# Layer 0's last two tiles of each chunk multiplied in high and low parts, with memory taken from layer 1's raw weights

## Chip, cores and metric

The kernel runs on one core of one Trainium2 chip. The metric is the device time of one execution in microseconds (us); times of several runs are given as their median. TensorE multiplies, VectorE and GpSimd work element by element, ScalarE applies activations and copies, SyncE issues transfers.

## What is computed

Three layers of compressed interactions. `x` is 512 x 40 x 16 (batch b, field m, feature d), each weight matrix has 128 rows.

```python
prev = x
for w, b in ((w0, b0), (w1, b1), (w2, b2)):
    h = prev.shape[1]                       # 40, 64, 64
    wr = w.reshape(128, h, 40)
    out = relu(einsum('bhd,bmd,ohm->bod', prev, x, wr) + b[None, :, None])
    prev = out[:, :64]
    direct.append(out[:, 64:])
y = concatenate(direct, axis=1).sum(-1) @ wl.T      # 512 x 1
```

## The kernel before

The 512 x 16 columns (b, d) are cut into 16 chunks of 512. For each chunk a layer is a row of matrix multiplications over tiles: a tile has up to 128 rows, each the product of one row of `prev` and one field row, and 512 columns. VectorE makes the products (`product0`, `product1`, `product2`), TensorE multiplies them with the weights into one PSUM accumulator for each layer (`sums0`, `sums1`, `sums2`), ScalarE adds bias and relu and writes the next layer's operands (`side_a`, `side_b`) and the rows that go to the output (`direct`), VectorE sums those over d (`sum01`, `sum2`).

Layer 0 uses the symmetry of x with x: 7 tiles of 120 rows for a chunk, made in 4 pieces of 2, 2, 2 and 1 tiles. Its operands are `own` (copied by ScalarE to PSUM, `own_to_psum`) and `shifted`. It is multiplied in float32 (L593). Layer 1 has 20 tiles of 128 rows, made and multiplied in 10 splits of 2 tiles. Splits 0 to 4 are side 0 (ready when `side_a` of layer 0 is), 5 to 9 side 1. A split's float32 product `z1` is cut into a high part in float32r by ScalarE (`high_part`, L436) and a low part, `z1 - z1_hi`, by GpSimd (`low_part`, L419). TensorE then makes three passes for each tile, high x high, low weights x high and high weights x low (L622 to L624), where a float32 multiplication stands otherwise. Products and parts lie in rings of 4 slots (`RING1`): the high part of split n overwrites that of split n - 4 and waits until TensorE has multiplied it (`z1_used`); the low part likewise. The splits that the table `WHOLE` names (all of chunk 0, the first four of chunk 1, two of the last chunk) are multiplied in float32 with `w1_raw` (L620). Layer 2 has the same 20 tiles, in 4 pieces, and only 64 of the 128 outputs: 80 short float32 multiplications (L643).

The order is written out by hand as a list for each engine and turn. In turn c TensorE does layer 2 of chunk c - 1, splits 0 to 4 of chunk c + 1, layer 0 of chunk c + 2, splits 5 to 9 of chunk c + 1. VectorE's and ScalarE's lists for a turn are in the functions `turn`. GpSimd has one list: `w1_lo`, then the low parts by number. SyncE issues the loads in the order they are needed, each behind a wait for the step that frees its memory. Across engines everything is ordered by semaphores, and a wait holds back what is behind it on the same engine. The wait that this text speaks of most:

```python
act.wait_ge(z1_made, n + 1)
if n >= RING1:
    act.wait_ge(z1_used, n - RING1 + 1)
nc.scalar.copy(z1_hi[:, n % RING1, :], z1[:, n % RING1, :])
```

In the profile names lose their numbers: `z` stands for z0, z1 and z2, `z_hi` for z1_hi and `acc` for the three accumulators.

Of the kernel before, what the change touches and what calls it, by code (L numbers as in the profile page):

```python
# [20 lines left out]
STARTS = M + SPT - 1  # L21
PAIR = 2
PAIRS = (T0 + PAIR - 1) // PAIR


T1 = M // 2
G = 4
# [32 lines left out]
def cin_kernel(nc, xs, xf, w0a, w0b, w1, w2, bias, wl, out):  # L60
# [7 lines left out]
    with ctx:  # L68
# [9 lines left out]
        w0_sb = sb("w0_sb", [P0, T0 * O])  # L78
        w1_hi = sb("w1_hi", [128, T1 * O], fp32r)
        w1_lo = sb("w1_lo", [128, T1 * O], fp32r)  # L80
        w1_raw = sb("w1_raw", [128, T1 * O])
        w2_sb = sb("w2_sb", [128, T1 * H])
        bias_sb = sb("bias_sb", [128, 3])
        wl_sb = sb("wl_sb", [128, 6])

        own = sb("own", [P0, CHUNK])
        shifted = sb("shifted", [P0, T0 * CHUNK])
# [15 lines left out]

        w0b_raw = z2[0:P0, 0:T0 * O]

# [21 lines left out]
        shifted_here = [sem(f"shifted_here{k}") for k in range(PAIRS)]  # L127
        fields_here = [[sem(f"fields{h}_{i}_here") for i in range(PART_RINGS[h])] for h in range(2)]
        z0_made = sem("z0_made")
        z0_used = sem("z0_used")  # L130
# [18 lines left out]
        def pair(k):  # L149

            return PAIR * k, min(PAIR * (k + 1), T0)

# [32 lines left out]
        def load_weights(eng, dst, src, width, here, part, r):  # L185

            columns = (((0, 0, G, G), (G, 4 * G, 2, 2)), ((PARTS[1][0], 2 * G, G, G),))[part]
            rows = ((32, 0), (32, 96)) if r == 0 else ((64, 32),)
            for at, first, step, n in columns:
                for pair_of in range(2):  # L190
                    for i, (count, row) in enumerate(rows):
                        p = H * pair_of + Q * i
                        col = (first + step * pair_of) * width
                        eng.dma_start(dst[p:p + count, (r * TX + at) * width:(r * TX + at + n) * width],  # L194
                                      bass.AP(src.tensor, src.offset + row * T1 * width + col,
                                              [[T1 * width, count], [1, n * width]])).then_inc(here, 16)

        def weight_loads(part, r):
# [3 lines left out]
        def _(sp):  # L202
# [39 lines left out]
            for k in range(PAIRS):  # L242
                load_shifted(0, k)
            load_weights(sp, w1_raw, w1, O, w1_here[0][0], 0, 0)
            load_fields(0, 0)
            load_weights(sp, w1_raw, w1, O, w1_here[0][1], 0, 1)
            load_weights(sp, w1_raw, w1, O, w1_here[1][0], 1, 0)
            load_fields(0, 1)
            load_weights(sp, w1_raw, w1, O, w1_here[1][1], 1, 1)
            load_own(1)  # L250
# [27 lines left out]
        def _(dve):  # L278
# [64 lines left out]
            def turn(c):  # L343
# [39 lines left out]
                p2(3)  # L383
# [28 lines left out]
        def _(pool):  # L412
            def low_part(n):

                pool.wait_ge(z1_hi_made, parted(n))
                if n >= RING1:
# [4 lines left out]

            pool.wait_ge(w1_hi_made, 1)
            nc.gpsimd.tensor_tensor(w1_lo[:, :], w1_raw[:, :], w1_hi[:, :].bitcast(fp32),  # L423
                                    ALU.subtract).then_inc(w1_lo_made, 1)
            for n in range(SPLITS * CHUNKS):
                if not whole(n):
                    low_part(n)

        @block.scalar
        def _(act):  # L430
            def high_part(n):

                act.wait_ge(z1_made, n + 1)
                if n >= RING1:
                    act.wait_ge(z1_used, n - RING1 + 1)
                nc.scalar.copy(z1_hi[:, n % RING1, :], z1[:, n % RING1, :]).then_inc(z1_hi_made, 1)  # L436

            def own_to_psum(q):
# [77 lines left out]
            def turn(c):  # L516
# [8 lines left out]
                hi(c + 1, 2)  # L525
                if inner:
                    direct1(c)
                    side_b1(c, 0)
# [12 lines left out]
                if c + 3 < CHUNKS:  # L541
                    own_to_psum(c + 3)
                if c + 2 < CHUNKS:
                    side_a0(c + 2)
                hi(c + 1, 9)
                if c + 2 < CHUNKS:
                    direct0(c + 2)
                    side_b0(c + 2, 0)
                    hi(c + 2, 0)
                    side_b0(c + 2, 1)  # L550
                    hi(c + 2, 1)
                    side_b0(c + 2, 2)
                    side_b0(c + 2, 3)
# [15 lines left out]
            act.wait_ge(small_here, 64)  # L569
            evacuate0(0)  # L570
            for h in range(2):
                for r in range(2):
                    act.wait_ge(w1_here[h][r], 16 * weight_loads(h, r))
            own_to_psum(1)
            nc.scalar.copy(w1_hi[:, :], w1_raw[:, :]).then_inc(w1_hi_made, 1)  # L575
            evacuate1(0)
# [6 lines left out]
        def _(pe):  # L583
            def sums0(q, k):
# [13 lines left out]
            def sums1(q, s):  # L598
# [9 lines left out]
                if whole(n):  # L608
                    pe.wait_ge(z1_made, n + 1)
                else:  # L610
                    if parted(n) == 1:
                        pe.wait_ge(w1_lo_made, 1)
                    pe.wait_ge(z1_lo_made, parted(n))
                for t in range(SPLIT):
                    at = slice(t * CHUNK, (t + 1) * CHUNK)
                    j = r * TX + t0 + t
                    of = slice(j * O, (j + 1) * O)
                    first, end = s == 0 and t == 0, s == SPLITS - 1 and t == SPLIT - 1
                    if whole(n):
                        last = nc.tensor.matmul(acc1[:, :], w1_raw[:, of], z1[:, slot, at], start=first, stop=end)  # L620
                        continue
                    nc.tensor.matmul(acc1[:, :], w1_hi[:, of], z1_hi[:, slot, at], start=first, stop=False)  # L622
                    nc.tensor.matmul(acc1[:, :], w1_hi[:, of], z1_lo[:, slot, at], start=False, stop=False)  # L623
                    last = nc.tensor.matmul(acc1[:, :], w1_lo[:, of], z1_hi[:, slot, at], start=False, stop=end)  # L624
                last.then_inc(z1_used, 1)

            def sums2(q, g):
# [11 lines left out]
                for t in range(a, b):  # L639
                    j = r * TX + t  # L640
                    for h in range(2):
                        at = j * CHUNK + h * HALF
                        last = nc.tensor.matmul(acc[H * h:H * (h + 1), :], w2_sb[:, j * H:(j + 1) * H],  # L643
                                                z2[:, at:at + HALF], start=g == 0 and t == a,
# [95 lines left out]
```

## Time and profile before

| | |
|---|---|
| median of 3 runs | 503.26 us (502.67 to 505.16) |
| profiled execution | 501.84 us, its span 500.0 us |
| TensorE busy | 481.5 us, 96% |
| VectorE busy | 442.6 us, 89% |
| GpSimd busy | 347.0 us, 69% |
| ScalarE busy | 314.0 us, 63% |
| granted TensorE clock, mean | 0.997 of full |

The span is the time between the first and the last instruction in the profile; the rest of the execution's time lies around it. Busy shares are means over the whole span, start and end included. PE is TensorE, PEld its weight loads, DVE VectorE, ACT ScalarE, POOL GpSimd, SP SyncE. Busy times of matmuls overlap each other, so what TensorE needs for a row of them is read from starts.

### The profile page before, as it was taken

How to read it: one execution, taken by the hardware profiler on the slowest of the kernel's cores; microseconds unless marked ns; L12 is line 12 of the kernel's file. 1: busy time of each engine (PE TensorE's matmuls, PEld its weight loads, DVE VectorE, ACT ScalarE, POOL GpSimd, SP SyncE). 2: the span in 40 equal slices, each digit the busy share in tenths (PEclk: the TensorE clock that was granted, in tenths of full speed). 3: DMA queues.
4: the chain of work that ended last, by engine and by line, in shares of the span. 5: the costliest groups of instructions: out<-in, count | busy, mean ns of one | idle time of the engine just before them, and what ended most of it. 6: DMA issues, size and time to landing. Idle time of an engine off the chain costs nothing.

```text
span 500.0 us, 6726 instructions
## 1 busy us (share of the span) xinstructions
PE 481.5 (96%) x2462; PEld 311.0 (62%) x2462; DVE 442.6 (89%) x328; ACT 314.0 (63%) x402; POOL 347.0 (69%) x149
## 2 busy tenths in 40 slices
PE   6799789999999999999999999999999999999998
PEld 2243345677676667667666766766676776766764
DVE  1396999999999999999999999999999899997874
ACT  1234558596676859667675957767594866758340
POOL 0003377887969888796979878796987879698600
PEclk9899999999999999999999999999999999999999
DMA  8999885563636365453646556364555535051000
GB/s 201 242 252 255 212 244 184 162 197 106 201 111 210 120 186 183 131 193 99 218 109 172 184 153 191 97 219 118 158 173 172 189 106 172 0 169 44 0 1 0
DMA packets 24668, 76.67 MB, mean 153 GB/s; under 512 B 4347, under 2 KB 6332, under 8 KB 22588
## 3 DMA queue, kind: packets, MB, share of 16 engines
q1 hardware_dynamic: 23108, 75.38, 51.3%
q10 hardware_dynamic: 1528, 0.87, 0.8%
q8 instruction: 19, 0.31, 0.3%
q14 instruction: 13, 0.11, 0.1%
HBM read 76.23 MB, written 0.00 MB: 152 GB/s over the span
## 4 chain that ended last, share of the span: by engine, by line
PE 86%; issue 4%; SPq 3%; POOL 2%; ACT 2%; DMA 2%; DVE 1%; DVEq 0%; POOLq 0%; ACTq 0%
PE acc L643 26%; PE acc L593 17%; PE acc L622 13%; PE acc L624 13%; PE acc L623 12%; PE acc L620 4%; POOL z_lo L419 2%; DMA fields<-xf 2%; SPq L218 1%; ACT z_hi L436 1%; SPq L194 1%; ACT prev L454 1%; DVE z L296 0%; SPq L209 0%; ACT prev L447 0%
## 5 line engine op out<-in xcount | busy, mean ns | idle before, releaser
L419 POOL TENSOR_TENSOR z_lo<-z,z_hi 128x1024 fp32r<-128x1024 f32 x144 | 341.2, 2393 | 92.5 <-ACT z_hi L436 92.1
L296 DVE TENSOR_TENSOR z<-prev,fields 128x1024 f32<-128x1024 f32 (+2 forms) x224 | 366.2, 1674 | 37.1 <-ACT prev L448 15.3
L436 ACT CAST z_hi<-z 128x1024 fp32r<-128x1024 f32 x144 | 151.0, 1048 | 76.1 <-PE acc L624 43.0
L643 PE MATMUL acc<-z,w_sb 128*64 128x256 f32 x1280 | 141.5, 381 | 0.0
L622 PE MATMUL acc<-z_hi,w_hi 128*128 128x512 f32 x288 | 121.7, 423 | 4.2 <-POOL z_lo L419 3.6
L643 PEld LDWEIGHTS acc<-z,w_sb 128*64 128x64 f32 x1280 | 90.7, 137 | 49.3 <-issue 5.4
L624 PE MATMUL acc<-z_hi,w_lo 128*128 128x512 f32 x288 | 113.5, 394 | 0.0
L623 PE MATMUL acc<-z_lo,w_hi 128*128 128x512 f32 x288 | 113.0, 392 | 0.0
L593 PE MATMUL acc<-z,w_sb 120*128 120x512 f32 x224 | 100.8, 601 | 6.1 <-DVE z L287 6.1
L454 ACT ACTIVATE prev<-acc,bias_sb 32x512 f32<-32x512 f32 x128 | 82.5, 644 | 2.5
L593 PEld LDWEIGHTS acc<-z,w_sb 120*128 120x128 f32 x224 | 42.8, 192 | 56.0 <-issue 54.9
L622 PEld LDWEIGHTS acc<-z_hi,w_hi 128*128 128x128 f32 x288 | 54.3, 188 | 27.3 <-POOL z_lo L419 9.0
L287 DVE TENSOR_TENSOR z<-own_ps,shifted 120x1024 f32<-120x1024 f32 x64 | 68.0, 1082 | 3.6 <-DMA shifted<-xs 3.5
L447 ACT ACTIVATE prev<-acc,bias_sb 64x512 f32<-64x512 f32 x32 | 20.7, 648 | 78.1 <-PE acc L593 66.8
L623 PEld LDWEIGHTS acc<-z_lo,w_hi 128*128 128x128 f32 x288 | 54.3, 189 | 14.4 <-issue 3.6
L624 PEld LDWEIGHTS acc<-z_hi,w_lo 128*128 128x128 f32 x288 | 54.2, 188 | 12.2
L620 PE MATMUL acc<-z,w_raw 128*128 128x512 f32 x64 | 28.3, 595 | 4.5 <-DVE z L296 4.5
L423 POOL TENSOR_TENSOR w_lo<-w_raw,w_hi 128x2560 fp32r<-128x2560 f32 x1 | 5.6, 5622 | 36.2 <-ACT w_hi L575 36.2
L620 PEld LDWEIGHTS acc<-z,w_raw 128*128 128x128 f32 x64 | 12.0, 190 | 19.6 <-issue 19.4
L461 ACT ACTIVATE direct<-acc,bias_sb 64x512 f32<-64x512 f32 x32 | 21.9, 684 | 0.8
L448 ACT ACTIVATE prev<-acc,bias_sb 64x512 f32<-64x512 f32 x32 | 20.9, 652 | 0.4
L513 ACT ACTIVATE direct<-acc,bias_sb 128x256 f32<-128x256 f32 x16 | 7.5, 469 | 12.3 <-PE acc L643 12.3
(33 smaller groups left out, 51.4 us busy)
## 6 DMA issues: line engine op xcount, KB each, us to landing
shifted<-xs SPq DMA_DIRECT2D x48, 384.0 KB
fields<-xf SPq DMA_DIRECT2D x32, 512.0 KB, 5.4
fields<-xf SPq DMA_DIRECT2D x16, 1024.0 KB, 5.3
fields<-xf SPq DMA_DIRECT2D x32, 256.0 KB, 6.7
shifted<-xs SPq DMA_DIRECT2D x48, 96.0 KB
own<-xs SPq DMA_DIRECT2D x16, 192.0 KB
shifted<-xs SPq DMA_DIRECT2D x16, 192.0 KB
own<-xs SPq DMA_DIRECT2D x16, 48.0 KB
```

The source lines that it names most:

```text
L287: nc.vector.tensor_tensor(z0[:, a * CHUNK:b * CHUNK].rearrange("p (t n) -> p t n", n=CHUNK), own_ps[:, None, :].to_broadcast([P0, b - a, C ...
L296: return nc.vector.tensor_tensor(z.rearrange("p (t n) -> p t n", n=CHUNK), prev[:, None, :].to_broadcast([128, b - a, CHUNK]), slot[:, at ...
L419: nc.gpsimd.tensor_tensor(z1_lo[:, slot, :], z1[:, slot, :], z1_hi[:, slot, :].bitcast(fp32), ALU.subtract).then_inc(z1_lo_made, 1)
L436: nc.scalar.copy(z1_hi[:, n % RING1, :], z1[:, n % RING1, :]).then_inc(z1_hi_made, 1)
L454: last = nc.scalar.activation(prev[1][Q * quadrant:Q * (quadrant + 1), :], acc[src:src + Q, :], RELU, bias=bias_sb[src:src + Q, layer:laye ...
L461: nc.scalar.activation(direct01[H * layer:H * (layer + 1), :], acc[H:O, :], RELU, bias=bias_sb[H:O, layer:layer + 1]).then_inc(direct_out, 1)
L593: last = nc.tensor.matmul(acc0[:, :], w0_sb[:, t * O:(t + 1) * O], z0[:, t * CHUNK:(t + 1) * CHUNK], start=t == 0, stop=t == T0 - 1)
L620: last = nc.tensor.matmul(acc1[:, :], w1_raw[:, of], z1[:, slot, at], start=first, stop=end)
L622: nc.tensor.matmul(acc1[:, :], w1_hi[:, of], z1_hi[:, slot, at], start=first, stop=False)
L623: nc.tensor.matmul(acc1[:, :], w1_hi[:, of], z1_lo[:, slot, at], start=False, stop=False)
L624: last = nc.tensor.matmul(acc1[:, :], w1_lo[:, of], z1_hi[:, slot, at], start=False, stop=end)
L643: last = nc.tensor.matmul(acc[H * h:H * (h + 1), :], w2_sb[:, j * H:(j + 1) * H], z2[:, at:at + HALF], start=g == 0 and t == a, stop=g == ...
```

## The change

- For chunks 2 to 15 the last two tiles of layer 0 are multiplied in three passes of high and low parts. ScalarE casts the high part (`high_part0`, behind split 4's), GpSimd makes the low part (`low_part0`, between the low parts of splits 4 and 5), and TensorE waits for it in `sums0`. The weights of these tiles are cut once at the start (`w0_hi`, `w0_lo`).
- Layer 0's pieces are 2, 2, 1 and 2 tiles, so that the last piece is the parted one.
- `w1_raw` has no memory of its own: it lies in `z2`, where layer 2's pieces 2 and 3 go. Piece 2 of chunk 0 therefore waits for both subtractions of `w1_lo` and for the last whole split of chunk 1. For the last chunk's two whole splits SyncE loads the weights of side 1 again, into `shifted`, after layer 0's last product.
- The arrays `w1_hi`, `w1_lo` and `w2_sb` are cut into two by `PARTS`, and `w1_hi` and `w1_lo` are made in two steps.
- VectorE makes layer 0's four products one after another near the start of a turn, and layer 2's piece 2 ahead of splits 8 and 9. ScalarE copies `own` ahead of split 8's high part, makes split 9's high part ahead of layer 0's side A, and `direct1` behind the first quarter of side B.

```diff
-PAIR = 2
-PAIRS = (T0 + PAIR - 1) // PAIR
+PAIR_TILES = ((0, 2), (2, 4), (4, 5), (5, 7))
+PAIRS = len(PAIR_TILES)
+PARTED0 = 2
+PART0 = PAIR_TILES[-1]
...
-        w1_raw = sb("w1_raw", [128, T1 * O])
...
+        z0_hi = sb("z0_hi", [P0, (PART0[1] - PART0[0]) * CHUNK], fp32r)
+        z0_lo = sb("z0_lo", [P0, (PART0[1] - PART0[0]) * CHUNK], fp32r)
...
+        w1_raw = (z2[:, PARTS[1][0] * CHUNK:][:, 0:2 * PARTS[1][0] * O],
+                  z2[:, (TX + PARTS[1][0]) * CHUNK:][:, 0:2 * (TX - PARTS[1][0]) * O])
+        w1_again = (shifted[:, 0:2 * PARTS[1][0] * O],
+                    shifted[:, 2 * PARTS[1][0] * O:T1 * O])
...
+                if c + 3 == CHUNKS:
+                    sp.wait_ge(z0_made, PAIRS * CHUNKS)
+                    for h in range(2):
+                        load_weights(sp, w1_again[h], w1, O, w1_again_here, h, 1)
...
                 if n >= PIECES:
                     dve.wait_ge(z2_used, n - PIECES + 1)
+                elif g >= 2:
+                    dve.wait_ge(w1_lo_made, 2)
+                    dve.wait_ge(z1_used, 1 + max(n for n in range(2 * SPLITS) if whole(n)))
...
                 p1(2)
+                if c == 0:
+                    p1(3)
+                    p1(4)
+                for k in range(PAIRS):
+                    p0(k)
                 if c > 0:
-                    p0(0)
-                    p0(1)
-                p1(3)
-                p1(4)
-                if c == 0:
-                    p0(0)
-                    p0(1)
+                    p1(3)
+                    p1(4)
                 p2(0)
                 p1(5)
-                p0(2)
                 p2(1)
-                p0(3)
                 p1(6)
                 p1(7)
-                if c < CHUNKS:
+                if c == LAST:
+                    sum01(c)
+                if c > 0:
+                    p2(2)
+                if c >= 1:
+                    sum2(c - 1)
+                if c < LAST:
                     sum01(c)
                 p1(8)
                 p1(9)
-                if c >= 1:
-                    sum2(c - 1)
-                p2(2)
+                if c == 0:
+                    p2(2)
                 p2(3)
...
+            def low_part0(q):
+
+                pool.wait_ge(z0_hi_made, q - PARTED0 + 1)
+                if q > PARTED0:
+                    pool.wait_ge(z0_used, PAIRS * q)
+                nc.gpsimd.tensor_tensor(z0_lo[:, :], z0[:, PART0[0] * CHUNK:PART0[1] * CHUNK],
+                                        z0_hi[:, :].bitcast(fp32), ALU.subtract).then_inc(z0_lo_made, 1)
...
-            for n in range(SPLITS * CHUNKS):
-                if not whole(n):
-                    low_part(n)
...
+            for q in range(CHUNKS):
+                for s in range(SPLITS):
+                    if s == SIDE and PARTED0 <= q + 1 < CHUNKS:
+                        low_part0(q + 1)
+                    if not whole(SPLITS * q + s):
+                        low_part(SPLITS * q + s)
...
                 hi(c + 1, 4)
+                if PARTED0 <= c + 2 < CHUNKS:
+                    high_part0(c + 2)
                 hi(c + 1, 5)
...
-                hi(c + 1, 8)
                 if c + 3 < CHUNKS:
                     own_to_psum(c + 3)
+                hi(c + 1, 8)
+                hi(c + 1, 9)
                 if c + 2 < CHUNKS:
                     side_a0(c + 2)
-                hi(c + 1, 9)
-                if c + 2 < CHUNKS:
                     direct0(c + 2)
...
+                if q >= PARTED0 and (a, b) == PART0:
+                    pe.wait_ge(w0_lo_made, 1)
+                    pe.wait_ge(z0_lo_made, q - PARTED0 + 1)
+                    for t in range(b - a):
+                        at, of = slice(t * CHUNK, (t + 1) * CHUNK), slice(t * O, (t + 1) * O)
+                        nc.tensor.matmul(acc0[:, :], w0_hi[:, of], z0_hi[:, at], start=False, stop=False)
+                        nc.tensor.matmul(acc0[:, :], w0_hi[:, of], z0_lo[:, at], start=False, stop=False)
+                        last = nc.tensor.matmul(acc0[:, :], w0_lo[:, of], z0_hi[:, at],
+                                                start=False, stop=a + t == T0 - 1)
```

GpSimd's whole list before, from the entry of its block on. `z_lo<-z,z_hi 128x1024` is a split's low part.

```order
L411 UNCONDITIONAL_BRANCH [waits barrier_Pool_Activation_PE_DVE_SP_gather]
L423 ISA
L423 TENSOR_TENSOR w_lo<-w_raw,w_hi 128x2560 [waits w1_hi_made]
L419 TENSOR_TENSOR z_lo<-z,z_hi 128x1024 [waits z1_used,z1_hi_made] x144
L68 UNCONDITIONAL_BRANCH
```

And with the change, up to the end of chunk 3's splits 0 to 4 (of the ten in a row, five are splits 5 to 9 of one chunk, and five splits 0 to 4 of the next):

```order
L466 TENSOR_TENSOR w_lo<-z,w_hi 128x1536 [waits w1_hi_made]
L466 TENSOR_TENSOR w_lo<-z,w_hi 128x1024 [waits w1_hi_made]
L469 TENSOR_TENSOR w_lo<-w_sb,w_hi 120x256 [waits w0_hi_made]
L453 TENSOR_TENSOR z_lo<-z,z_hi 128x1024 [waits z1_used,z1_hi_made]
L461 TENSOR_TENSOR z_lo<-z,z_hi 120x1024 [waits z0_hi_made]
L453 TENSOR_TENSOR z_lo<-z,z_hi 128x1024 [waits z1_used,z1_hi_made] x10
L461 TENSOR_TENSOR z_lo<-z,z_hi 120x1024 [waits z0_used,z0_hi_made]
L453 TENSOR_TENSOR z_lo<-z,z_hi 128x1024 [waits z1_used,z1_hi_made] x10
```

One 120x1024 step has come in behind each chunk's split 4, 14 in all.

ScalarE before, in turn 2 from the high part of split 2 to side A of layer 0 (`z1_hi<-z1` is a split's high part):

```order
L436 CAST z1_hi<-z1 128x1024 [waits z1_used,z1_made]
L461 ACTIVATE direct01<-acc1,bias_sb 64x512 [waits feat01_done]
L454 ACTIVATE prev1_1<-acc1,bias_sb 32x512 [waits z2_made]
L454 ACTIVATE prev1_1<-acc1,bias_sb 32x512
L436 CAST z1_hi<-z1 128x1024 [waits z1_used,z1_made]
L454 ACTIVATE prev1_1<-acc1,bias_sb 32x512 x2
L436 CAST z1_hi<-z1 128x1024 [waits z1_used,z1_made] x2
L513 ACTIVATE direct2<-acc2,bias_sb 128x256 [waits feat2_done,z2_used]
L436 CAST z1_hi<-z1 128x1024 [waits z1_used,z1_made] x3
L443 COPY own_ps<-own 120x512 [waits z0_made,own_here]
L447 ACTIVATE prev0_0<-acc0,bias_sb 64x512 [waits z1_made,z0_used]
```

And with the change, in the same turn from the high part of split 3 on:

```order
L485 CAST z1_hi<-z1 128x1024 [waits z1_used,z1_made]
L510 ACTIVATE prev1_1<-acc1,bias_sb 32x512 x2
L485 CAST z1_hi<-z1 128x1024 [waits z1_used,z1_made]
L492 CAST z0_hi<-z0 120x1024 [waits z0_used,z0_made]
L485 CAST z1_hi<-z1 128x1024 [waits z1_used,z1_made]
L569 ACTIVATE direct2<-acc2,bias_sb 128x256 [waits feat2_done,z2_used]
L485 CAST z1_hi<-z1 128x1024 [waits z1_used,z1_made] x2
L499 COPY own_ps<-own 120x512 [waits z0_made,own_here]
L485 CAST z1_hi<-z1 128x1024 [waits z1_used,z1_made] x2
L503 ACTIVATE prev0_0<-acc0,bias_sb 64x512 [waits z1_made,z0_used]
```

The cast of layer 0's high part stands between splits 4 and 5, and split 9's high part has moved ahead of layer 0's side A.

VectorE with the change, in turn 2 from product 2 of layer 1 to its product 9. Before, the third and fourth layer-0 product stood behind product 5 and behind layer 2's second piece (`z2`, 128x3072), and both sums ahead of its third piece (128x2048).

```order
L324 TENSOR_TENSOR z1<-prev0_0,fields0_1 128x1024 [waits z1_lo_made,fields0_1_here] x2
L315 TENSOR_TENSOR z0<-own_ps,shifted 120x1024 [waits z0_used,shifted_here0,own_in_psum]
L315 TENSOR_TENSOR z0<-own_ps,shifted 120x1024 [waits z0_used,shifted_here1]
L315 TENSOR_TENSOR z0<-own_ps,shifted 120x512 [waits z0_used,shifted_here2]
L315 TENSOR_TENSOR z0<-own_ps,shifted 120x1024 [waits z0_used,shifted_here3]
L324 TENSOR_TENSOR z1<-prev0_0,fields1_1 128x1024 [waits z1_lo_made,fields1_1_here] x2
L324 TENSOR_TENSOR z2<-prev1_0,fields0_0 128x3072 [waits z2_used,prev1_0_made]
L324 TENSOR_TENSOR z1<-prev0_1,fields0_1 128x1024 [waits z1_lo_made,prev0_1_made]
L324 TENSOR_TENSOR z2<-prev1_1,fields0_0 128x3072 [waits z2_used,prev1_1_made]
L324 TENSOR_TENSOR z1<-prev0_1,fields0_1 128x1024 [waits z1_lo_made] x2
L324 TENSOR_TENSOR z2<-prev1_0,fields1_0 128x2048 [waits z2_used]
```

All four layer-0 products now stand in one row ahead of products 3 and 4.

## Rows read from the trace of the kernel before

**Rows 1.** The page, part 1: busy time, share of span, instructions.

```profile
PE 481.5 (96%) x2462; PEld 311.0 (62%) x2462; DVE 442.6 (89%) x328; ACT 314.0 (63%) x402; POOL 347.0 (69%) x149
```

**Rows 2.** The page, part 4: shares of the chain that ended last.

```profile
PE 86%; issue 4%; SPq 3%; POOL 2%; ACT 2%; DMA 2%; DVE 1%; DVEq 0%; POOLq 0%; ACTq 0%
```

**Rows 3.** The chain that ended last, in order: start us, us, what.

```profile
14.25 10.18 DMA fields<-xf
...
107.69 8.79 PE acc L643 x80
...
222.96 8.78 PE acc L643 x80
...
238.84 6.01 PE acc L593 x14
...
453.49 8.78 PE acc L643 x80
```

**Rows 4.** Table of stages: bounds, length, busy time (instructions) by engine, clock, DMA.

```profile
60.00:78.00 18.00, 15.37 (x50) 9.04 (x50) 16.73 (x13) 9.18 (x12) 11.82 (x6) 1.00 0.83 247
222.90:251.70 28.80, 28.80 (x157) 19.58 (x156) 27.34 (x21) 20.40 (x27) 23.62 (x11) 1.00 0.52 160
```

**Rows 5.** Timeline of TensorE in turn 6: start us, us, instruction, [idle before].

```profile
222.89 8.86 PE L643 MATMUL acc<-z,w_sb 128*64 128x256 f32 x80
...
231.67 0.51 PE L622 MATMUL acc<-z_hi,w_hi 128*128 128x512 f32 x1
...
238.68 6.17 PE L593 MATMUL acc<-z,w_sb 120*128 120x512 f32 x14
...
250.18 0.39 PE L622 MATMUL acc<-z_hi,w_hi 128*128 128x512 f32 x1
...
251.32 0.40 PE L624 MATMUL acc<-z_hi,w_lo 128*128 128x512 f32 x1
251.65 1.73 PE L643 MATMUL acc<-z,w_sb 128*64 128x256 f32 x13
```

**Rows 6.** Timeline of GpSimd in turn 6: splits 4 to 8, then 9, 0, 1.

```profile
234.57 11.77 POOL L419 TENSOR_TENSOR z_lo<-z,z_hi 128x1024 fp32r<-128x1024 f32 x5 [2.79 <-ACT z_hi L436]
247.44 7.18 POOL L419 TENSOR_TENSOR z_lo<-z,z_hi 128x1024 fp32r<-128x1024 f32 x3 [1.10 <-ACT z_hi L436]
```

**Rows 7.** Timeline of ScalarE in turn 6: split 4's high part, layer 0's side A.

```profile
233.44 1.06 ACT L436 CAST z_hi<-z 128x1024 fp32r<-128x1024 f32 x1 [2.77 <-PE acc L624]
...
244.89 0.65 ACT L447 ACTIVATE prev<-acc,bias_sb 64x512 f32<-64x512 f32 x1 [3.91 <-PE acc L593]
```

**Rows 8.** GpSimd's line L419: ns min/median/max of all low parts.

```profile
L419 POOL TENSOR_TENSOR z_lo<-z,z_hi x144: 2352/2388/2441, 57.6 to 473.5; 128x1024 fp32r<-128x1024 f32 x144
```

**Rows 9.** Timeline of GpSimd in turn 0: low parts of splits 6 to 9.

```profile
67.12 9.45 POOL L419 TENSOR_TENSOR z_lo<-z,z_hi 128x1024 fp32r<-128x1024 f32 x4 [3.75 <-ACT z_hi L436]
```

**Rows 10.** Timeline of TensorE in turns 0 and 1: first and last multiplication of split 6, split 0.

```profile
69.57 0.50 PE L622 MATMUL acc<-z_hi,w_hi 128*128 128x512 f32 x1 [0.46 <-POOL z_lo L419]
...
70.83 0.40 PE L624 MATMUL acc<-z_hi,w_lo 128*128 128x512 f32 x1
...
87.67 0.50 PE L622 MATMUL acc<-z_hi,w_hi 128*128 128x512 f32 x1 [0.60 <-ACT prev L454]
```

**Rows 11.** Timeline of VectorE in turn 6.

```profile
230.22 1.22 DVE L287 TENSOR_TENSOR z<-own_ps,shifted 120x1024 f32<-120x1024 f32 x1
231.36 3.35 DVE L296 TENSOR_TENSOR z<-prev,fields 128x3072 f32<-128x3072 f32 x1
234.62 0.68 DVE L287 TENSOR_TENSOR z<-own_ps,shifted 120x512 f32<-120x512 f32 x1
...
237.48 0.68 DVE L332 TENSOR_REDUCE feat<-direct 128x32 f32<-128x512 f32 x1
...
240.84 4.48 DVE L296 TENSOR_TENSOR z<-prev,fields 128x2048 f32<-128x2048 f32 x2
```

More of the change, by code:

```diff
@@ L128, in cin_kernel @@
         fields_here = [[sem(f"fields{h}_{i}_here") for i in range(PART_RINGS[h])] for h in range(2)]
+        w1_again_here = sem("w1_again_here")
+        w0_hi_made = sem("w0_hi_made")
+        w0_lo_made = sem("w0_lo_made")
+        z0_hi_made = sem("z0_hi_made")
+        z0_lo_made = sem("z0_lo_made")
         z0_made = sem("z0_made")
@@ L185, in load_weights @@
         def load_weights(eng, dst, src, width, here, part, r):
-            columns = (((0, 0, G, G), (G, 4 * G, 2, 2)), ((PARTS[1][0], 2 * G, G, G),))[part]
+            a, b = PARTS[part]
+            columns = (((0, 0, G, G), (G, 4 * G, 2, 2)), ((0, 2 * G, G, G),))[part]
             rows = ((32, 0), (32, 96)) if r == 0 else ((64, 32),)
@@ L193, in load_weights, with weight_tile @@
                         col = (first + step * pair_of) * width
-                        eng.dma_start(dst[p:p + count, (r * TX + at) * width:(r * TX + at + n) * width],
+                        to = (r * (b - a) + at) * width
+                        eng.dma_start(dst[p:p + count, to:to + n * width],
                                       bass.AP(src.tensor, src.offset + row * T1 * width + col,
                                               [[T1 * width, count], [1, n * width]])).then_inc(here, 16)
+        def weight_tile(part, r, t):
+            a, b = PARTS[part]
+            return r * (b - a) + t - a
         def weight_loads(part, r):
@@ L420, in low_part @@
                                         ALU.subtract).then_inc(z1_lo_made, 1)
-            pool.wait_ge(w1_hi_made, 1)
-            nc.gpsimd.tensor_tensor(w1_lo[:, :], w1_raw[:, :], w1_hi[:, :].bitcast(fp32),
-                                    ALU.subtract).then_inc(w1_lo_made, 1)
-            for n in range(SPLITS * CHUNKS):
-                if not whole(n):
-                    low_part(n)
+            def low_part0(q):
[4 more added lines that the diff above has]
+                                        z0_hi[:, :].bitcast(fp32), ALU.subtract).then_inc(z0_lo_made, 1)
+            for h in range(2):
+                pool.wait_ge(w1_hi_made, h + 1)
+                nc.gpsimd.tensor_tensor(w1_lo[h][:, :], w1_raw[h], w1_hi[h][:, :].bitcast(fp32),
+                                        ALU.subtract).then_inc(w1_lo_made, 1)
+            pool.wait_ge(w0_hi_made, 1)
+            nc.gpsimd.tensor_tensor(w0_lo[:, :], w0_sb[:, PART0[0] * O:PART0[1] * O], w0_hi[:, :].bitcast(fp32),
+                                    ALU.subtract).then_inc(w0_lo_made, 1)
+            for q in range(CHUNKS):
[4 more added lines that the diff above has]
+                        low_part(SPLITS * q + s)
         @block.scalar
@@ L591, in sums0 @@
                 pe.wait_ge(z0_made, PAIRS * q + k + 1)
+                if q >= PARTED0 and (a, b) == PART0:
[7 more added lines that the diff above has]
+                                                start=False, stop=a + t == T0 - 1)
+                    last.then_inc(z0_used, 1)
+                    return
                 for t in range(a, b):
@@ L608, in sums1 @@
                 if whole(n):
+                    if q == LAST:
+                        pe.wait_ge(w1_again_here, 16 * sum(weight_loads(h, 1) for h in range(2)))
+                    raw = w1_raw if q < LAST else w1_again
                     pe.wait_ge(z1_made, n + 1)
@@ L619, in sums1 @@
                     if whole(n):
-                        last = nc.tensor.matmul(acc1[:, :], w1_raw[:, of], z1[:, slot, at], start=first, stop=end)
+                        last = nc.tensor.matmul(acc1[:, :], raw[h][:, of], z1[:, slot, at], start=first, stop=end)
                         continue
-                    nc.tensor.matmul(acc1[:, :], w1_hi[:, of], z1_hi[:, slot, at], start=first, stop=False)
-                    nc.tensor.matmul(acc1[:, :], w1_hi[:, of], z1_lo[:, slot, at], start=False, stop=False)
-                    last = nc.tensor.matmul(acc1[:, :], w1_lo[:, of], z1_hi[:, slot, at], start=False, stop=end)
+                    nc.tensor.matmul(acc1[:, :], w1_hi[h][:, of], z1_hi[:, slot, at], start=first, stop=False)
+                    nc.tensor.matmul(acc1[:, :], w1_hi[h][:, of], z1_lo[:, slot, at], start=False, stop=False)
+                    last = nc.tensor.matmul(acc1[:, :], w1_lo[h][:, of], z1_hi[:, slot, at], start=False, stop=end)
                 last.then_inc(z1_used, 1)
@@ L639, in sums2 @@
                 for t in range(a, b):
[L640 removed]
+                    j = weight_tile(g // 2, r, t)
                     for h in range(2):
[L642 to L643 removed]
+                        at = (r * TX + t) * CHUNK + h * HALF
+                        last = nc.tensor.matmul(acc[H * h:H * (h + 1), :], w2_sb[g // 2][:, j * H:(j + 1) * H],
                                                 z2[:, at:at + HALF], start=g == 0 and t == a,
```

42 lines of the change are left out of this document (26 added, 16 removed).

## The prediction

> **What bounds the kernel now.** I read the page's busy table first [rows 1]: TensorE is busy for 96% of the span, VectorE 89%, GpSimd 69%, ScalarE 63%. The chain that ended last [rows 2] is 86% TensorE. In order of time [rows 3] that chain has the layer-2 block of 80 multiplications (L643, 8.78 us) at 107.69 us for turn 2 and at 453.49 us for turn 14. The 12 turns between take 345.8 us, so a turn is 28.82 us, and inside one TensorE never waits: the table of stages [rows 4] has it busy for 28.80 of 28.80 us in turn 6, with VectorE at 27.34, ScalarE at 20.40 and GpSimd at 23.62 us. So there is room for 5.2 us on GpSimd as a mean over the turn. The question is where in the turn that room lies.
>
> I take turn 6, which starts with L643 at 222.89 us, as the model, and write times from there. On TensorE [rows 5] the five splits of side 0 begin at 8.78, behind layer 2, and run to 15.79, layer 0's seven tiles follow, then splits 5 to 9; split 9 begins at 27.29 (250.18), and the next turn at 28.76 (251.65). On GpSimd [rows 6] the low parts of splits 4 to 8 run without a gap from 11.68 (234.57) for 11.77 us, 2.354 us each. Before them GpSimd stands idle for 2.79 us, released by ScalarE's high part. ScalarE [rows 7] in turn had waited 2.77 us for TensorE: the high part of split 4 writes the ring's slot of split 0, and may start only when split 0 has been multiplied (10.55). Thus the low parts of split 4 and all later ones in the turn **cannot start before split 0 is multiplied**, whatever room GpSimd has earlier. Now that costs nothing: six low parts fit, split 9's ends at 26.93 (its start, 247.44, plus one pitch), 0.36 us before TensorE wants it.
>
> **The change, part by part.**
>
> (a) Multiplications. Seven fp32 tiles take 6.01 us [rows 3] (238.84, L593), 0.859 us each; a pass on high or low parts takes 0.23 us (250.18 to 251.32 is five of them) [rows 5], three of them 0.69 us. Two tiles save 0.34 us per chunk, for the 14 chunks from 2 on. Taken alone this makes a turn 28.48 us. The passes have 120 rows in place of 128; the columns, 512, are the same, and I take the same time.
>
> (b) One more GpSimd step per turn, 120x1024, which stands between the low parts of splits 4 and 5, and so on the wrong side of the wait above. Its price is in no row. The nearest is 128x1024, 2.354 us back to back; the bound from below is that price scaled by 120/128, 2.21 us; from above the longest single one, 2.44 us [rows 8]. I take 2.354, the same number of elements in each partition.
> The Trainium skill (GPSIMD Engine Reference, Specifications) says that core k owns partitions 16k to 16k+15, so 120 partitions still use all eight cores and the step is no shorter; by that rule the turn below stands, by the scaled price it would be 0.15 us shorter.
>
> Now the sum for a turn. Split 4's low part starts at 11.68 as before, since layer 2's block and split 0 are untouched. Then seven steps instead of five plus one: low 4, the new one, low 5 to 9, 7 x 2.354 = 16.48, ends at 28.16. TensorE restarts 0.10 us after a low part it waits for (67.12 + 2.354 to 69.57) [rows 9, 10], at 28.26. Its own work would have brought it there at 27.29 - 0.34 = 26.95, so it **waits 1.3 us**. From split 9's first multiplication to its sixth a waited-for split takes 1.26 us (69.57 to 70.83) [rows 10], and from there to the next turn's layer 2 0.33 us (251.32 to 251.65) [rows 5]. The turn is 28.26 + 1.26 + 0.33 = 29.85 us, 1.03 us more than 28.82. The saving of (a) lies inside the wait and is worth nothing. Nothing lets the wait shrink from turn to turn, because the GpSimd run is anchored to TensorE's split 0 of the same turn.
>
> (c) How many turns. The new low part is made in turns 0 to 13. In turn 0 the four low parts of splits 6 to 9 run back to back from 67.12 [rows 9], after 3.75 us of idle time, because product 6 on VectorE comes late; in the new order VectorE has done the same work by then (four layer-0 products, product 5 and layer 2's second piece), and the new low part (ready when the high part of layer 0 is cast, near 61.6) and low part 5 fit ahead of 67.12. So turn 0 costs and saves nothing. Turns 1 to 13 cost 13 x 1.03 = 13.4 us. Turns 14 and 15 have no layer-0 work: no change.
>
> (d) VectorE's new order. The steps of a turn are the same, 27.34 us busy [rows 4] of a turn that is now 29.85, so 2.5 us are idle. Layer 0's four products stand together after product 2, ahead of products 3 and 4, which TensorE wants at 13 us and later. From product 0 at -4.50 (see (e)) the order runs, by the steps between starts in [rows 11]: three products of 1.14, four of layer 0 (3 x 1.14 + 0.68), products 3 and 4, layer 2's first piece at about 5.2 us, 3.26, product 5, 3.26, products 6 and 7, layer 2's third piece 2.24, two sums (0.68 the longer), product 8; product 9 starts at about 19.6. It waits for low part 5, which now ends at 11.68 + 3 x 2.354 = 18.74. Free, by a cover of 0.8 us; without it the wait would fall into VectorE's idle time.
>
> (e) ScalarE's new order. One cast of 1.06 us more, in the 2.77 us in which it waited before. Side A of layer 0 now stands behind the high part of split 9, which waits for split 5 on TensorE: 15.79 + 5.67 + 1.39 = 22.85, cast until 24.0, two activations of 0.65 until 25.3 [rows 7]. VectorE's next product 0 starts at 25.35, 4.50 ahead of the next turn, and some 2 us later than now. Product 9 then starts at 19.6 and ends at 20.7; the cast of split 9 wants it by 22.85: about 2.1 us are left. Layer 1's activations end near 7.7, ahead of split 0 at 8.78. Free.
>
> (f) Start. The raw weights of layer 1 lie where layer 2's products 2 and 3 go; product 2 of chunk 0 now waits for both weight subtractions and for the splits multiplied whole. All of these come before TensorE's first parted split, while the product is issued behind product 9 of turn 0: free. The two subtractions have as many elements together as the one they replace. Layer 0's last piece of chunk 0 is two tiles instead of one, so 0.5 us more on VectorE (0.68 to 1.22 us); the chain there hangs on the fields until 24.4 us (14.25 + 10.18) [rows 3], so free. The fields of chunk 2 no longer queue on SyncE behind layer 0's last product of turn 0, so product 0 of chunk 2 may come up to 1 us earlier, and TensorE's wait of 0.60 us at 87.67 for layer 1's activations [rows 10] may go. I take -0.6, between 0 and that.
>
> (g) End. SyncE fetches six pieces of raw weights again in turn 13, behind the last layer-0 product; they are wanted by split 5 in turn 14, some 40 us later. The fields of chunk 15 queue behind these issues (0.6 us each at most) and have 10 us. Free. Sum: 13.4 - 0.6 = **+12.8 us**.
>
> The profiled execution took 501.84 us, 500.0 of it the span; so 514.6 us for its like. It is 1.4 us under the median of the three runs, 503.26; on that median the change gives 516.1 us, which I forecast as 516.0. A measurement of this kernel can tell about 0.5% (2.5 us) from no change.
>
> **Rivals.**
> 1. TensorE stays the bound, faster: 13 turns x 0.34 = 4.4 us less, 498.9 us. It decides if split 9's low part ends by 26.9 us of the turn, that is, if the seven steps take 2.17 us or less each, or if low part 4 could start 1.3 us earlier. For it speaks GpSimd's mean load, 23.62 + 2.35 of 28.48 us. Against it: all 144 low parts took 2.35 us or more [rows 8], and the 2.77 us wait for split 0 is in each turn. Chance 0.12.
> 2. A mixed case: the new step is much cheaper than its neighbours, or the runs close up, and a turn lies between 28.6 and 29.5: 500 to 511 us, about 507. The scaled price alone gives 29.70, 514.1 us, and is within my forecast. Chance 0.10, of which about half within 0.5% of no change.
> 3. A second loop joins: product 0 late behind split 9's cast, then VectorE, then the next split 9's cast. It needs the 2.1 us of (e) to be gone; each turn would then take perhaps 0.5 us more, 13 x 0.5 = 6.5, 522.5 us. For it speaks that VectorE has 27.3 us of work; against it the idle time in (d). Chance 0.10.
> 4. The clock falls in the new waits. Between 60 and 78 us TensorE was busy for only 15.37 of 18.00 us and was granted 1.00 [rows 4], the 2.4 GHz level; the new waits are a smaller share, 1.3 of 29.85. Inside case 3's chance.
> 5. The high-and-low passes of 120 rows are not faster than fp32: it would change nothing, since GpSimd sets the turn. No chance of its own.
>
> **Numbers.** Forecast 0.68, rival 1 0.12, rival 2 0.10, rivals 3 and 4 0.10. The range reaches from the upper part of rival 2 (508) to the lower part of rival 3 (521); left out are rival 1, half of rival 2 and a part of 3, 0.2 together. Faster by over 0.5%: rival 1 and a little of rival 2, 0.13. Within 0.5%: 0.05. Slower: 0.82.
>
> **What would show it.** Right: layer 2's block every 29.85 us; TensorE idle ahead of splits 8 and 9 with GpSimd as releaser, about 1.3 us a turn; GpSimd in one run of seven steps from 11.7 us of the turn; the chain of waits with GpSimd at far over its 2%; VectorE waiting 2 to 3 us a turn. A turn of 28.5 us and no such waits is rival 1. GpSimd idle inside the run of seven, released by ScalarE's casts, is rival 3. A 120x1024 step of 2.2 us or less makes (b) wrong; low part 4 starting before split 0's end makes the anchor wrong.

## The result, and the profile after

The changed kernel takes 518.87 us (median of 4 runs, 516.76 to 519.41), the kernel before on the same chip 504.11 us. The ratio is 1.0298, with a 95% interval of 1.0265 to 1.0331: slower, as forecast, by 14.8 us where 12.8 stood in the sum.

The page of the change, its busy table and the shares of the chain that ended last (to be read beside [rows 1, 2]):

```profile
PE 487.8 (94%) x2490; PEld 315.0 (61%) x2490; DVE 440.7 (85%) x328; ACT 325.9 (63%) x418; POOL 380.3 (74%) x165
...
PE 63%; POOL 14%; DMA 8%; issue 6%; SPq 5%; DVE 2%; ACT 2%; POOLq 0%; DVEq 0%; ACTq 0%
```

GpSimd gained 33 us of work and is now 14% of the chain where it was 2%; TensorE fell from 86% to 63%. The chain in order of time shows where in a turn:

```profile
111.78 8.78 PE acc L717 x80
...
227.12 2.41 POOL z_lo L453
...
231.23 8.78 PE acc L717 x80
...
256.95 2.48 POOL z_lo L453
...
261.14 8.78 PE acc L717 x80
...
470.24 8.78 PE acc L717 x80
```

Layer 2's block opens turn 2 at 111.78 and turn 14 at 470.24: 358.46 us in 12 turns, 29.87 us each (28.82 before [rows 3]; the forecast said 29.85). In every one the chain passes through a low part on GpSimd just ahead of the next turn. The table of stages for turn 6 (231.2 to 261.1) puts the engines side by side, to be read against [rows 4]:

```profile
231.20:261.10 29.90, 29.01 (x159) 19.71 (x158) 27.29 (x22) 21.26 (x28) 26.07 (x12) 1.00 0.49 155
```

No engine but TensorE is busy for nearly the whole turn: GpSimd has 26.07 of 29.90 us, VectorE 27.29. The granted clock is 1.00, the 2.4 GHz level, so these waits did not cost the clock. What holds the turn is a sequence, and the timelines of that turn show it. TensorE, split 7 to the next turn, and then GpSimd:

```profile
256.53 0.39 PE L698 MATMUL acc<-z_hi,w_lo 128*128 128x512 f32 x1
257.10 0.50 PE L696 MATMUL acc<-z_hi,w_hi 128*128 128x512 f32 x1 [0.18 <-POOL z_lo L453]
...
259.47 0.51 PE L696 MATMUL acc<-z_hi,w_hi 128*128 128x512 f32 x1 [0.71 <-POOL z_lo L453]
...
261.07 1.30 PE L717 MATMUL acc<-z,w_sb 128*64 128x256 f32 x10
```

```profile
242.83 2.43 POOL L453 TENSOR_TENSOR z_lo<-z,z_hi 128x1024 fp32r<-128x1024 f32 x1 [2.87 <-ACT z_hi L485]
245.22 2.42 POOL L461 TENSOR_TENSOR z_lo<-z,z_hi 120x1024 fp32r<-120x1024 f32 x1
247.59 16.52 POOL L453 TENSOR_TENSOR z_lo<-z,z_hi 128x1024 fp32r<-128x1024 f32 x7
```

GpSimd starts split 4's low part 11.67 us into the turn (242.83 - 231.16; 11.68 before), after an idle time of 2.87 us like the 2.79 us of [rows 6], and then runs without a gap: low 4, the new step, low 5 to 9, and two of the next chunk. Low 9 ends at 247.59 + 5 x 2.36 = 259.39 and split 9 starts on TensorE at 259.47, 28.31 us into the turn (forecast 28.26). The idle times in brackets count only what no modelled matmul end covers; from start to start, split 9's first multiplication is 1.11 us behind split 8's last, which started at 258.36, where 0.23 us is usual, and split 8's first 0.57 us behind split 7's last.

The start shows a second thing. Split 6 of turn 0 starts on TensorE at 73.00 us, 3.4 us later than before (69.57 [rows 10]). Two causes can be read on VectorE:

```profile
26.17 3.49 DVE L324 TENSOR_TENSOR z<-prev,fields 128x1024 f32<-128x1024 f32 x3 [5.82 <-DMA fields<-xf]
...
60.62 0.69 DVE L315 TENSOR_TENSOR z<-own_ps,shifted 120x512 f32<-120x512 f32 x1 [0.27 <-DMA shifted<-xs]
62.65 1.23 DVE L315 TENSOR_TENSOR z<-own_ps,shifted 120x1024 f32<-120x1024 f32 x1 [1.33 <-DMA shifted<-xs]
```

The first product of layer 1 starts when the fields have landed, at 26.17 instead of 24.52; and in turn 0 the last two products of layer 0, now moved forward, wait for `shifted`, which is still on its way.

### The profile page after: what moved, and what is told of

It is laid out like the page before. It is cut to its first block, busy times and chain, and to the rows that moved or that the text cites. A ratio compares the mean times of both kernels' runs of the same rounds, so it can differ in the third digit from the quotient of the medians.

```text
span 516.7 us, 6864 instructions
## 1 busy us (share of the span) xinstructions
PE 487.8 (94%) x2490; PEld 315.0 (61%) x2490; DVE 440.7 (85%) x328; ACT 325.9 (63%) x418; POOL 380.3 (74%) x165
## 4 chain that ended last, share of the span: by engine, by line
PE 63%; POOL 14%; DMA 8%; issue 6%; SPq 5%; DVE 2%; ACT 2%; POOLq 0%; DVEq 0%; ACTq 0%
PE acc L717 25%; POOL z_lo L453 13%; PE acc L696 10%; PE acc L698 8%; PE acc L697 8%; PE acc L663 7%; DMA shifted<-xs 6%; SPq L242 2%; SPq L213 2%; DVE z L324 2%; DMA fields<-xf 1%; POOL z_lo L461 1%; PE acc L658 1%; PE acc L657 1%; PE acc L656 1%
## 5 line engine op out<-in xcount | busy, mean ns | idle before, releaser
L324 DVE TENSOR_TENSOR z<-prev,fields 128x1024 f32<-128x1024 f32 (+2 forms) x224 | 361.0, 1678 | 51.5 <-ACT prev L504 36.3
L696 PE MATMUL acc<-z_hi,w_hi 128*128 128x512 f32 x288 | 119.1, 413 | 15.3 <-POOL z_lo L453 15.0
L663 PE MATMUL acc<-z,w_sb 120*128 120x512 f32 x168 | 78.3, 613 | 6.3 <-DVE z L315 6.3
L315 DVE TENSOR_TENSOR z<-own_ps,shifted 120x1024 f32<-120x1024 f32 (+1 forms) x64 | 66.0, 1085 | 6.6 <-DMA shifted<-xs 6.5
L697 PEld LDWEIGHTS acc<-z_lo,w_hi 128*128 128x128 f32 x288 | 54.2, 188 | 10.5 <-issue 0.5
L663 PEld LDWEIGHTS acc<-z,w_sb 120*128 120x128 f32 x168 | 32.5, 195 | 43.4 <-issue 42.0
L461 POOL TENSOR_TENSOR z_lo<-z,z_hi 120x1024 fp32r<-120x1024 f32 x14 | 33.7, 2409 | 3.4 <-ACT z_hi L492 3.4
L466 POOL TENSOR_TENSOR w_lo<-z,w_hi 128x1536 fp32r<-128x1536 f32 (+1 forms) x2 | 5.9, 2966 | 37.0 <-ACT w_hi L632 37.0
L694 PE MATMUL acc<-z 128*128 128x512 f32 x56 | 26.2, 628 | 3.6 <-DVE z L324 3.6
L694 PEld LDWEIGHTS acc<-z 128*128 128x128 f32 x56 | 11.1, 200 | 18.7 <-issue 18.7
```

What stands on the lines that cost most here:

```text
L315: nc.vector.tensor_tensor(z0[:, a * CHUNK:b * CHUNK].rearrange("p (t n) -> p t n", n=CHUNK), own_ps[:, None, :].to_broadcast([P0, b - a, C ...
L324: return nc.vector.tensor_tensor(z.rearrange("p (t n) -> p t n", n=CHUNK), prev[:, None, :].to_broadcast([128, b - a, CHUNK]), slot[:, at ...
L461: nc.gpsimd.tensor_tensor(z0_lo[:, :], z0[:, PART0[0] * CHUNK:PART0[1] * CHUNK], z0_hi[:, :].bitcast(fp32), ALU.subtract).then_inc(z0_lo_m ...
L694: last = nc.tensor.matmul(acc1[:, :], raw[h][:, of], z1[:, slot, at], start=first, stop=end)
L696: nc.tensor.matmul(acc1[:, :], w1_hi[h][:, of], z1_hi[:, slot, at], start=first, stop=False)
L697: nc.tensor.matmul(acc1[:, :], w1_hi[h][:, of], z1_lo[:, slot, at], start=False, stop=False)
```

## Experiments

The theory from the prediction: GpSimd's run of low parts from split 4 on is tied to TensorE's split 0 of the same turn by the ring of four slots, and with one more step it ends after TensorE wants split 9. Rival: GpSimd, ScalarE or VectorE has too much to do as a whole, wherever the step stands.

**Run 1: the same step, earlier.** GpSimd makes layer 0's low part ahead of split 4's, in the time in which it is idle, and ScalarE its high part too:

```diff
-                    if s == SIDE and PARTED0 <= q + 1 < CHUNKS:
+                    if s == (SIDE - 1 if q + 1 > PARTED0 else SIDE) and PARTED0 <= q + 1 < CHUNKS:
                         low_part0(q + 1)
...
+                if PARTED0 < c + 2 < CHUNKS:
+                    high_part0(c + 2)
                 hi(c + 1, 4)
-                if PARTED0 <= c + 2 < CHUNKS:
+                if c + 2 == PARTED0:
                     high_part0(c + 2)
```

> The change, with layer 0's high and low part made ahead of those of split 4 from chunk 3 on (chunk 2's stays where it is), so that the new GpSimd step falls into the 2.9 us in which GpSimd waits for split 0. Theory (GpSimd's run from split 4 on is anchored to TensorE's split 0, and has one step too many): a turn falls from 29.87 to 28.5 us, TensorE no longer waits before splits 8 and 9, and the time is about 501 us. Rival (GpSimd has too much to do as a whole, or VectorE and ScalarE with their new order set the turn): the turn stays within 0.2 us of 29.87, 517 to 519 us, and the waits only move.

Measured: 508.36 us, ratio 1.0098 (1.0062 to 1.0135). No work was taken away and 10.5 us went, so most of the cost is the place of the step, as the theory has it. But a turn is 29.17 us on the mean, not 28.5: a second thing holds it now. TensorE waits at split 0, and ScalarE runs without a gap from split 9's high part to it. The timeline of ScalarE, and of TensorE at the end of that stretch:

```profile
248.60 1.06 ACT L485 CAST z_hi<-z 128x1024 fp32r<-128x1024 f32 x1 [1.87 <-PE acc L700]
249.55 0.65 ACT L503 ACTIVATE prev<-acc,bias_sb 64x512 f32<-64x512 f32 x1
...
256.31 0.65 ACT L503 ACTIVATE prev<-acc,bias_sb 64x512 f32<-64x512 f32 x1
...
261.70 1.30 ACT L510 ACTIVATE prev<-acc,bias_sb 32x512 f32<-32x512 f32 x2
```

```profile
263.06 0.50 PE L698 MATMUL acc<-z_hi,w_hi 128*128 128x512 f32 x1 [0.27 <-ACT prev L510]
```

The change puts split 9's high part, which waits for split 5 on TensorE (1.87 us), ahead of layer 0's side A, ready before it. From 248.60 to 263.06 are 14.46 us on ScalarE, from split 0 (233.90 in this turn) to 248.60 are 14.70 us on TensorE: a loop of 29.16 us.

GpSimd is not quite out of that loop. The new step does not fit wholly into its idle time, and TensorE waits for split 4's low part too:

```profile
237.32 11.90 POOL L453 TENSOR_TENSOR z_lo<-z,z_hi 128x1024 fp32r<-128x1024 f32 x5
```

```profile
239.29 0.40 PE L700 MATMUL acc<-z_hi,w_lo 128*128 128x512 f32 x1
239.78 0.50 PE L698 MATMUL acc<-z_hi,w_hi 128*128 128x512 f32 x1
```

That low part is done 2.38 us after 237.32, at 239.70. Split 4 starts 5.88 us behind split 0 (5.62 in the change), and its second multiplication 0.34 us behind its first where 0.22 us is usual: together 0.38 us of the 14.70. In the change the same stretch of TensorE, from split 0 to split 9's high part, takes 14.32 us (239.94 to 254.26 in turn 6), so the loop over ScalarE alone would be 14.46 + 14.32 = 28.78 us, an estimate from these rows. VectorE is not in that loop: it starts split 3's product at 258.29 and needs 1.2 us for it, while ScalarE comes to its high part only at 260.63.

**Run 2: layout and orders without the parts.** `PARTED0 = CHUNKS`, so all of layer 0 is multiplied in float32.

> The change with all of layer 0 multiplied in float32 (no high and low parts of its products), everything else as in the change: pieces of 2, 2, 1 and 2 tiles, layer 1's raw weights in layer 2's memory, the new orders on VectorE and ScalarE. Theory (order and layout are free in a turn and cost 1 to 3.5 us once, at the start): turns of 28.8 us, 505 to 508 us. Rival (the new orders on VectorE and ScalarE cost in each turn): turns of 29.3 us or more, 512 us or more.

Measured: 510.13 us, ratio 1.0124 (1.0094 to 1.0155). Turns of 29.10 us on the mean, and 25.3 us instead of 24.1 for turn 14. My expectation of 505 to 508 missed: the new orders do cost in each turn when nothing else is slower. The rival's 29.3 us was too much. The loop over ScalarE gives the number: 14.65 us from split 0 to split 9's high part (236.69 to 251.34 in turn 6, with layer 0 in float32), and 14.46 us on ScalarE.

**Run 3: half a step.** `PAIR_TILES = ((0, 2), (2, 4), (4, 6), (6, 7))`: only the last tile is parted.

> The change with one tile of layer 0 parted instead of two, so that the added GpSimd step has 512 columns and takes about 1.2 us. Theory (TensorE waits only for what exceeds the 1.1 us that GpSimd had spare after split 0): the run of low parts ends at 27.0 us of the turn and TensorE comes there at 27.1, the turn is 28.7 us, and of the loss in each turn nothing is left: about 504 us. Rival (each microsecond on GpSimd costs in proportion): half of the loss stays, turns of 29.35 us, 512 us.

Measured: 505.68 us, ratio 1.0032 (1.0007 to 1.0057), turns of 28.92 us. Half the elements do not cost half the loss but a tenth of it (0.10 of 1.05 us a turn): the cost has a threshold, at the room that GpSimd had after split 0. The turn is 0.2 us above the expected 28.7, and that too is the loop over ScalarE. In turn 6, split 0 on TensorE and split 9's high part on ScalarE:

```profile
233.51 0.50 PE L696 MATMUL acc<-z_hi,w_hi 128*128 128x512 f32 x1
```

```profile
247.97 1.06 ACT L485 CAST z_hi<-z 128x1024 fp32r<-128x1024 f32 x1 [1.63 <-PE acc L698]
```

These are 14.46 us on TensorE, and with the 14.46 us on ScalarE 28.92.

**Runs 4 to 6: ScalarE's order.** Side A of layer 0 ahead of split 9's high part, as in the kernel before; in run 4 on top of run 1, in run 5 on the change alone, in run 6 on run 2.

```diff
                 hi(c + 1, 8)
-                hi(c + 1, 9)
                 if c + 2 < CHUNKS:
                     side_a0(c + 2)
+                hi(c + 1, 9)
+                if c + 2 < CHUNKS:
                     direct0(c + 2)
```

> The early low part of the run before it (508.4 us, turns of 29.16 us) with side A of layer 0 again ahead of split 9's high part on ScalarE, as in the kernel before. Theory (with GpSimd freed, a loop over ScalarE holds the turn: split 5 multiplied, its high part of split 9, then without a gap to layer 1's side B, on which split 0 waits; 14.45 us on ScalarE and 14.7 us on TensorE): side A now runs in the time in which ScalarE waited for split 5, the loop is 1.3 us shorter and TensorE is the bound again: turns of 28.5 us, 499 to 501 us, about 1% less than before. Rival (VectorE's order or GpSimd sets the 29.16 us): turns stay at 29.1 us, 508 us.

Measured: 500.02 us, ratio 0.9924 (0.9896 to 0.9951), turns of 28.43 us: **both moves together make the kernel 0.8% faster than before**. The table of stages has TensorE busy throughout turn 6 of this kernel, and GpSimd with the same 26 us of work as in the change:

```profile
223.50:252.00 28.50, 28.50 (x159) 19.91 (x158) 27.31 (x21) 21.45 (x28) 26.20 (x12) 1.00 0.50 162
```

> The change with side A of layer 0 again ahead of split 9's high part on ScalarE, the low part of layer 0 where the change has it. Theory (GpSimd's run of seven behind split 0 sets the turn, ScalarE's loop has 0.7 us to spare): turns of 29.87 us, no difference from the change, 517 to 519 us. Rival (ScalarE's loop and GpSimd's run add up): turns of 29.5 us or less, 514 us or less.

Measured: 517.67 us, ratio 1.0276 (1.0232 to 1.0321), turns of 29.86 us. Removing the loop over ScalarE alone gives nothing that can be measured. In the change it has 1.1 us to spare (layer 1's last activation ends at 238.84, split 0 starts at 239.94); the 0.7 us of the expectation took the 29.16 us of run 1 for the loop alone.

> All of layer 0 in float32, with the change's layout and orders, and side A of layer 0 again ahead of split 9's high part. Theory (the 29.10 us of the run without the parts come from ScalarE's loop): turns of 28.8 us as in the kernel before, 505 to 506 us. Rival (they come from VectorE's order): turns of 29.1 us, 510 us.

Measured: 503.6 us, ratio 1.0007 (0.998 to 1.0034), turns of 28.82 us (345.8 for 12). So all that run 2 lost comes from the one exchange on ScalarE; the memory, the pieces and VectorE's order cost nothing that can be measured, in the turns or at the start.

**Runs 7 to 10: the start.** First the kernel before, unchanged.

> The kernel before once more, to see how far its start varies from run to run. If the fields of chunk 0 land 1.6 us later only because of the change, they land at 24.5 us here as in the first profile; if that varies by itself, they land anywhere between 24 and 27 us, and the time moves with them. Turns of 28.82 us in both cases, 502.7 to 505.2 us.

Measured: 504.24 us, ratio 1.001 (0.9984 to 1.0035). Turns again 28.82 us. But turn 2 begins at 112.04 us where it began at 107.62 in the first profile: 4.4 us in one and the same kernel. The first product of layer 1 had its fields at 25.18 instead of 24.52, and turn 1 took 32.95 us instead of 29.41. Two things can be read. VectorE's product 0 of chunk 2 started late (78.43 us, after 3.21 us of idle time; 75.61 and 1.27 us in the first profile; the profile names no engine for either wait, and the cause stays open), so split 0 was held for 2.54 us (0.60 [rows 10]). Behind that wait the granted clock fell, to the 1.2 GHz level for a part of the next stretches:

```profile
90.49 0.50 PE L622 MATMUL acc<-z_hi,w_hi 128*128 128x512 f32 x1 [2.54 <-ACT prev L454]
```

```profile
88.00:92.00 4.00, 1.51 (x5) 1.24 (x6) 4.00 (x4) 2.38 (x4) 2.84 (x2) 0.88 0.11 40
92.00:96.00 4.00, 4.00 (x14) 3.18 (x13) 4.00 (x3) 1.85 (x2) 1.84 (x1) 0.69 0.41 123
```

A pass takes 0.43 us there instead of 0.23 us, for eight passes. The longer wait is 1.9 us and the lower clock 1.6 us of the 3.5 us that turn 1 took longer. In the first profile both stretches were granted 1.00.

Then the change with VectorE's old turn 0 and layer 0 parted from chunk 3 on.

> The change with VectorE's order in turn 0 as before (layer 0's last two products behind product 5 and layer 2's second piece) and layer 0 parted from chunk 3 on instead of 2. Turns 1 to 13 stay at 29.87 us. If the new turn 0 costs time (VectorE waits there for the shifted transfers of chunk 2, 1.6 us in the profile), the time falls by 1 to 2.5 us, to 516.5 to 518 us. If the difference at the start is only what varies from run to run, it stays within 0.5 us of 518.9.

Measured: 517.81 us, ratio 1.0282 (1.0242 to 1.0321), in 6 runs from 515.93 to 521.42. That is no answer: between the two expectations and within the spread. The profile had turn 0 end at 80.14 and turn 1 take 34.23 us, with a wait of 3.25 us at split 0 and a granted clock of 0.57 from 92 to 96 us.

The same start on the fastest kernel:

> The fastest version so far (early low part, side A ahead of split 9's high part; 500.0 us, turns of 28.43 us), with VectorE's turn 0 as in the kernel before and layer 0 parted from chunk 3 on. Turns 2 to 13 stay at 28.43 us. In the profiles so far turn 1 took 29.4 to 34.2 us with the old turn 0 and 28.5 to 30.1 with the new one, while turn 1 began earlier with the old one by 1 to 3 us. If the new turn 0 is what makes turn 1 regular (the fields of chunk 2 leave SyncE earlier), this kernel is slower by 0 to 3 us, 500 to 503 us; if the new turn 0 costs, it is faster by 1 to 2.5 us, 497.5 to 499 us.

Measured: 498.62 us, ratio 0.9901 (0.9871 to 0.9932), beside 0.9924 for run 4. The time lies in the range for a new turn 0 that costs, but the intervals overlap; turns of 28.43 us in both, turn 2 beginning at 111.91 here and at 109.80 there. Neither order of turn 0 is shown to be better.

And the change again:

> The changed kernel once more, as a second look at its start. Turns 2 to 13 at 29.87 us again. If the start varies from run to run, layer 2's block of turn 2 begins anywhere between 108 and 114 us; if the change fixes it, within 0.5 us of 111.7 us. The time is 516.8 to 519.4 us.

Measured: 518.1 us, ratio 1.0273 (1.0237 to 1.0309), turns of 29.85 us. Turn 2 began at 110.88, further from 111.7 than a start fixed by the change would allow. Over the profiles it began at 107.6 and 112.0 in the kernel before, and at 111.7 and 110.9 in the change.

## Why the prediction held, and where it was off

- **What bounds the kernel, and the anchor.** Right. The low part of split 4 starts at 11.67 us of a turn with the change and at 11.68 without; run 1 moved the step across that wait and got 10.5 us back, and run 3 showed the threshold. Split 9 starts 28.31 us into the turn, 1.36 us later than the 26.95 us of TensorE's own work.
- **(a) The multiplications.** Right in kind, small in size: 0.34 us was the estimate for a turn, and with nothing in the way 0.38 us came (12 turns in 345.80 us in run 6 and in 341.19 us in run 4). In the change it is worth nothing, as said.
- **(b) The new step.** Right. The row of its line has a median of 2412 ns for 14 steps of 120x1024, beside a median of 2391 ns for 128x1024 in the same profile (2388 before [rows 8]):

```profile
L453 POOL TENSOR_TENSOR z_lo<-z,z_hi x144: 2352/2391/2466, 59.3 to 490.3; 128x1024 fp32r<-128x1024 f32 x144
L461 POOL TENSOR_TENSOR z_lo<-z,z_hi x14: 2369/2412/2420, 65.0 to 454.4; 120x1024 fp32r<-120x1024 f32 x14
```

  Eight partitions fewer save nothing; the price scaled by rows, 2.21 us, is refuted. The Trainium skill (GPSIMD Engine Reference, Specifications) gives each core 16 partitions of its own, core k those from 16k to 16k+15, so 120 rows still reach into the eighth core. The row agrees with that.
- **The sum for a turn.** 29.85 us forecast, 29.87 found.
- **(d) VectorE.** Right. Product 0 started 4.46 us ahead of the turn (226.70, forecast 4.50), and VectorE waits there 2.6 us (2.5).
- **(e) ScalarE.** "Free" is right for the change and only there. I wrote that layer 1's activations end near 7.7 us, ahead of split 0 at 8.78; they do (7.68). I did not say that this 1.1 us belongs to a turn of 29.85 us, and is used up in a turn of 28.5. So rival 1, where TensorE stays the bound, could not have given its 498.9 us with this order: by the estimate under run 1 that loop would have held the turn at 28.78 us, and the time near 504 us.
- **(c) and (f) The start.** Here two terms failed: turn 0 was not free, and the sum of the two turns was no gain. I had turn 0 free and took 0.6 us off turn 1. In the profile turn 0 ended 3.4 us later, and turn 1 was 0.66 us longer than in the first profile of before (0.43 in the sum: 1.03 - 0.6). For turn 0 I had not looked whether `shifted` of chunk 2 has landed when the moved products want it. In six of the eight profiles with the new turn 0 it had not, and VectorE waited there for 0.6 to 2.1 us in all (1.60 in the first; none in run 10). What remains of the 3.4 us is mainly the later fields of chunk 0 (26.17 for 24.52). The new GpSimd step is not the cause: in both profiles of the change GpSimd stood idle just before split 6's low part (0.81 and 0.83 us), released by ScalarE. For turn 1 the direction was right: split 0 there waited 0.60, 2.54, 3.25 and 1.41 us in the four profiles with the old turn 0, and 0.53 us at most in the eight with the new one. A part of the 2.0 us between 12.8 and 14.8 is 13 turns that are 1.05 instead of 1.03 us longer, 0.3 us; the rest lies in the start. How much of it the change causes, and how much is spread, stays open.
- **(g) The end.** Right: turn 14 took 24.10 us, before 24.12.

## What to carry to other kernels

An engine's mean load says little about whether one more step fits: GpSimd had 5 us free in a turn of 28.8, but only about 1.1 us of it behind the wait that tied its run to TensorE (of the 2.35 us of the new step, 1.3 us came out as waiting). Find that wait, count the steps behind it, and put new work ahead of it. And slack is a property of a turn of a certain length: after each repair work out again which loop is next, for here the second, a wait put ahead of work that was ready, showed only when the first was gone.

## What the runs showed that was not expected

The start of one and the same kernel varies by more than the difference between some of the versions: turn 2 began at 107.6 and at 112.0 us in two profiles of the kernel before, where the twelve turns from there on take 345.80 us in both. A single profile of each kernel cannot say what a change does to its start.

Part of that spread is TensorE's clock. After 2.75 us of waiting in the first profile of the kernel before, and 2.76 us in run 7, TensorE does the same 16 float32 instructions of layer 1:

```profile
52.06 7.10 PE L620 MATMUL acc<-z,w_raw 128*128 128x512 f32 x16 [2.75 <-DVE z L296]
```

```profile
52.72 8.80 PE L620 MATMUL acc<-z,w_raw 128*128 128x512 f32 x16 [2.76 <-DVE z L296]
```

The first was granted 1.00 all along, the second 0.69 from 52 to 56 us and 0.88 from 56 to 60. After the same wait the clock fell in one execution and not in the other. The 1.3 us of waiting in each turn of the change never brought it down: in both profiles of the change the granted clock is 1.00 from 80 to 480 us.
